# A conditioned transformer block: the lead-in reordered, its second group given float32 left rows, and the conditioning products moved ahead of the loop

**Profiler page.** How to read it: one execution, slowest core, us unless ns; L and a number is a source line. 1 busy time by engine, 2 the same in 40 slices (tenths; PEclk the granted TensorE clock), 3 DMA queues, 4 the chain that set the end, 5 groups by cost and what they waited for, 6 DMA issues and landing times.

```text
span 154.1 us, 4975 instructions
## 1 busy us (share of the span) xinstructions
PE 145.9 (95%) x1941; PEld 116.5 (76%) x1941; DVE 98.8 (64%) x290; ACT 91.6 (59%) x215; POOL 82.6 (54%) x238
## 2 busy tenths in 40 slices
PE   7988798999999999999999999999999999999992
PEld 2666566687877778788878887776799889888882
DVE  6579899478698698898788888863263443111102
ACT  3057975477888585496477568558942652562240
POOL 7107741744685973682780883647658777412110
PEclk9999999999999999999999999999999999999999
DMA  2892350004720049100100000000000111110111
GB/s 72 245 268 56 96 189 4 22 16 137 195 79 18 19 98 210 34 7 4 28 5 4 24 7 0 6 0 4 0 0 4 40 40 38 43 38 0 38 38 38
DMA packets 11832, 8.35 MB, mean 54 GB/s; under 512 B 1097, under 2 KB 11138, under 8 KB 11810
## 3 DMA queue, kind: packets, MB, share of 16 engines
q1 hardware_dynamic: 11810, 8.05, 19.6%
HBM read 6.23 MB, written 1.20 MB: 48 GB/s over the span
## 4 chain that ended last, share of the span: by engine, by line
PE 78%; DVE 12%; issue 2%; ACT 2%; DMA 2%; SPq 2%; ACTq 0%; DVEq 0%
PE upper L1224 13%; PE upper L926 9%; PE lower L917 8%; PE upper L907 7%; PE lower L977 6%; PE upper L898 6%; PE upper L977 5%; PE upper L867 3%; DVE nm L725 3%; PE upper L933 2%; PE lower L954 2%; DVE nm L731 2%; DMA k<-kt 2%; PE lower L943 2%; PE upper L910 2%
## 5 line engine op out<-in xcount | busy, mean ns | idle before, releaser
L506 ACT ACTIVATE ex<-lower 128x1024 f32<-128x1024 f32 x32 | 31.0, 1020 | 23.0 <-PE lower L917 23.0
L725 DVE TENSOR_REDUCE nm<-upper 128x4 f32<-128x512 f32 x32 | 20.6, 685 | 6.6 <-PE upper L910 6.6
L1224 PE MATMUL upper<-w,hg 128*128 128x144 f32 (+2 forms) x160 | 21.3, 286 | 0.0
L1224 PEld LDWEIGHTS upper<-w,hg 128*128 128x128 f32 (+2 forms) x160 | 20.2, 189 | 0.6
L731 DVE TENSOR_REDUCE nm<-upper 128x8 f32<-128x1024 f32 x16 | 19.4, 1215 | 0.0
L556 ACT ACTIVATE hg<-lower 128x256 f32<-128x256 f32 (+1 forms) x21 | 7.9, 382 | 16.9 <-PE lower L978 16.7
L926 PE MATMUL upper<-ex,vp 128*32 128x128 f32 x512 | 17.3, 276 | 0.4 <-DVE nm L725 0.4
L372 POOL TENSOR_TENSOR km<-kt,few 128x768 f32<-128x768 f32 x6 | 8.8, 1468 | 15.2 <-ACT kt L528 15.2
L907 PE MATMUL upper<-km,qt 32*128 32x384 f32 x128 | 14.8, 531 | 1.1 <-DVE qa L739 0.6
L835 DVE TENSOR_TENSOR fr<-upper,gates 128x144 f32<-128x144 f32 x16 | 4.7, 305 | 16.3 <-PE upper L1224 16.2
L926 PEld LDWEIGHTS upper<-ex,vp 128*32 128x32 f32 x512 | 13.0, 109 | 2.6 <-issue 0.9
(11 more groups left out here) (161 smaller groups left out, 337.0 us busy)
## 6 DMA issues: line engine op xcount, KB each, us to landing
gates<-gate_d SPq DMA_DIRECT2D x1, 1152.0 KB, 7.4
out_x<-yo SPq DMA_DIRECT2D x7, 144.0 KB, 1.9
gates<-gate_d SPq DMA_DIRECT2D x1, 864.0 KB, 6.3
xs<-in_x SPq DMA_DIRECT2D x4, 144.0 KB, 2.6
xs<-in_x SPq DMA_DIRECT2D x2, 288.0 KB, 5.7
bl<-left_d SPq DMA_DIRECT2D x1, 512.0 KB, 4.9
qt<-kt SPq DMA_DIRECT2D x6, 64.0 KB
k<-kt SPq DMA_DIRECT2D x24, 9.0 KB
```

Source lines behind the costliest of these rows:

```text
L506: nc.scalar.activation(ex[:, b % 2, 2 * i:2 * i + 2, :], lower[:, 2 * i:2 * i + 2, :], ACT.Exp, scale=SCALE).then_inc(ex_ready, 1)
L725: nc.vector.tensor_reduce(nm[:, r, TILE * j + MROW:TILE * j + MROW + 4], bank(4 + j).rearrange("p (h m) -> p h m", h=4), AX.X, ALU.max, ne ...
L1224: mm = nc.tensor.matmul(bank(6 + b)[:, 0:D], hg[0:n, g % 2, c, b * N:(b + 1) * N], w2[0:n, c, :], start=(c == 0), stop=(c == NCH - 1))
```

**Timings so far.**

| | before |
|---|---|
| device time, median of three runs | 155.75 us (154.97 to 156.51) |
| profiled execution: its time, its span | 156.13 us, 154.1 us |
| busy in the span: TensorE, VectorE, ScalarE, GpSimd | 145.9, 98.8, 91.6, 82.6 us |
| TensorE busy in 5 us stretches from 0 to 40 us | 3.95, 4.59, 4.27, 4.00, 4.24, 5.00, 5.00, 5.00 us |
| VectorE busy in the same stretches | 3.50, 2.70, 4.88, 4.58, 4.62, 2.91, 3.96, 3.84 us |
| granted TensorE clock in all of them | 1.00 |

**Task.**

```python
def _ln(x):
    mu = jnp.mean(x, axis=-1, keepdims=True)
    var = jnp.mean(jnp.square(x - mu), axis=-1, keepdims=True)
    return (x - mu) * jax.lax.rsqrt(var + EPS)

def _modulate(x, shift, scale):
    return x * (1.0 + scale[:, None, :]) + shift[:, None, :]

def _attn(x, w_qkv, b_qkv, w_proj, b_proj):      # H = 16 heads of HD = 9
    ...
    scores = jnp.einsum('bhnd,bhmd->bhnm', q, k) * HD ** (-0.5)
    attn = jax.nn.softmax(scores, axis=-1)
    out = jnp.einsum('bhnm,bhmd->bhnd', attn, v)
    ...
# x: (16, 128, 144), t_emb: (16, 144), all float32
ada = jax.nn.silu(t_emb) @ w_ada + b_ada
shift_a, scale_a, gate_a, shift_f, scale_f, gate_f = jnp.split(ada, 6, axis=-1)
x = x + gate_a[:, None, :] * _attn(_modulate(_ln(x), shift_a, scale_a), w_qkv, b_qkv, w_proj, b_proj)
h = _modulate(_ln(x), shift_f, scale_f)
h = jax.nn.gelu(h @ w_fc1 + b_fc1, approximate=True) @ w_fc2 + b_fc2
return x + gate_f[:, None, :] * h
```

**Modification.** The first group goes batch by batch through statistics, normalising, turning and modulating, with the first batch turned ahead of the conditioning product; the two products of the silu go from VectorE to GpSimd, and the first conditioning weights are loaded from ScalarE's queue. For batch 0, keys and queries are computed ahead of the fourth heads. The second group (batches 2 and 3) takes the float32 pair for its left features, so the spreading of the left rows through TensorE (`spread`, `bl_first`) goes, and `left_parts` begins with the third group. The products for the gates and for the second half's modulation go out of units 0 and 1 of the loop and into the lead-in. Several memsets go from VectorE to GpSimd; VectorE normalises the second and third groups between the two halves of a row maximum, and the left rows are spread in two transfers, one for each half of the network. The loads on the queue are reordered. In the diff, lines of only "..." mark what is left out; all waits that only count differently are among it.

```diff
         gate_d = nc.dram_tensor("gate_d", [B, 2 * D], F32, kind="Internal").ap()
...
+            def left_rows_out(f):
+                sp.wait_ge(rows_ready, 2 * f + 2)
+                sp.dma_start(left_d[f], left_r[:, 2 * f * LEFT:2 * (f + 1) * LEFT]).then_inc(left_out[f], 16)
+
+            def left_rows_in(f):
+                src = left_d[f]
+                sp.wait_ge(left_out[f], 16)
+                sp.dma_start(bl[f][:, :, :], bass.AP(tensor=src.tensor, offset=src.offset,
+                             ap=[[0, P], [1, B * 2 * LEFT]])).then_inc(bl_in[f], 16)
+
             sp.dma_start(cs[:, :, :], cond).then_inc(cond_in, 16)
             x_load(0)
-            sp.dma_start(wa[:, :, 0:2 * D], w_ada[:, :, 0:2 * D]).then_inc(wa_in[0], 16)
             sp.dma_start(wm[:, C_K:C_Q], w_main[:, C_K:C_Q]).then_inc(wk_in, 16)
+            sp.wait_ge(wf_zero, 1)
             sp.dma_start(wf[0:2 * LEFT, :], w_few).then_inc(wf_in, 16)
+            sp.dma_start(few[:, :], masks).then_inc(few_in, 16)
             sp.dma_start(wm[:, C_Q:C_P], w_main[:, C_Q:C_P]).then_inc(wqv_in, 16)
             x_load(1)
-            sp.dma_start(few[:, :], masks).then_inc(few_in, 16)
+            sp.dma_start(wa[:, :, 2 * D:6 * D], w_ada[:, :, 2 * D:6 * D]).then_inc(wa_in[1], 16)
             x_load(2)
             left_rows_load(0, 0, C_P)
-            sp.dma_start(wa[:, :, 2 * D:6 * D], w_ada[:, :, 2 * D:6 * D]).then_inc(wa_in[1], 16)
             x_load(3)
+            left_rows_out(0)
             x_load(4)
             x_load(5)
             left_rows_load(1, C_P, C_F)
+            left_rows_in(0)
             sp.dma_start(wm[:, C_P:C_F], w_main[:, C_P:C_F]).then_inc(wp_in, 16)
 
-            sp.wait_ge(rows_ready, 4)
-            sp.dma_start(left_d, left_r[:, :]).then_inc(left_out, 16)
-            sp.wait_ge(left_out, 16)
-            sp.dma_start(bl[:, :, :], bass.AP(tensor=left_d.tensor, offset=left_d.offset,
-                         ap=[[0, P], [1, B * 4 * LEFT]])).then_inc(bl_in, 16)
+            left_rows_out(1)
+            sp.wait_ge(gates_copied, 1)
+            sp.dma_start(gate_d, gate_r[:, :]).then_inc(gate_out, 16)
             left_rows_load(2, C_F, WCOLS)
+            left_rows_in(1)
             sp.dma_start(wm[:, C_F:WCOLS], w_main[:, C_F:WCOLS]).then_inc(wh_in, 16)
...
-            sp.wait_ge(fourth_set, 1)
-            fourth_heads(2)
...
+            sp.wait_ge(gate_out, 16)
             gates_load(0, 0, 0, 4)
+            sp.wait_ge(fourth_set, 1)
+            fourth_heads(2)
...
+            nc.gpsimd.memset(wf[:, :], 0.0).then_inc(wf_zero, 1)
...
+            nc.gpsimd.memset(vp[:, :, :].rearrange("p r w -> p (r w)"), 0.0).then_inc(slots_set, 1)
+            pool.wait_ge(silu_step, 2)
+            nc.gpsimd.tensor_tensor(ct[:, 0, :], cs[:, 0, :], ce[:, 0, :], ALU.mult).then_inc(silu_ready, 1)
+            nc.gpsimd.tensor_tensor(ct[0:CBIAS, 1, :], cs[0:CBIAS, 1, :], ce[0:CBIAS, 1, :], ALU.mult).then_inc(silu_ready, 1)
+            pool.wait_ge(ones_set, 1)
+            for b in range(GB):
+                pool.wait_ge(ve_first, b + 1)
+                nc.gpsimd.tensor_tensor(rs[:, b:b + 1], ve[:, b:b + 1], mhalf[:, 0:1], ALU.pow).then_inc(rs_first, 1)
...
-            nc.gpsimd.memset(vp[:, :, :].rearrange("p r w -> p (r w)"), 0.0).then_inc(slots_set, 1)
+            pool.wait_ge(slots_set, 1)
+            for r in range(VRING):
+                nc.gpsimd.memset(slots(r)[:, :, :, HD], 1.0).then_inc(slots_set, 1)
...
-                ph, g, p, n = G // GROUPS, G % GROUPS, G % RING, G - 1
-                src, at_batch = (bl_first, g * GB - GB) if G <= FIRST // GB else (bl, g * GB)
-                shift, scale = 2 * ph * LEFT, (2 * ph + 1) * LEFT
-                sh = src[:, at_batch:at_batch + GB, shift:shift + LEFT]
+                ph, g, p, n = G // GROUPS, G % GROUPS, G % RING, G - 2
+                src = bl[ph][:, g * GB:(g + 1) * GB]
+                sh = src[:, :, 0:LEFT]
...
-            rstd(0)
             rstd(1)
-            pool.wait_ge(first_ready, 1)
-            left_parts(1)
+            weight_adds(0)
+            weight_adds(1)
             rstd(2)
-            for step in range(4):
-                weight_adds(step)
+            pool.wait_ge(bl_in[0], 16)
             left_parts(2)
+            weight_adds(2)
+            weight_adds(3)
...
+            act.dma_start(wa[:, :, 0:2 * D], w_ada[:, :, 0:2 * D]).then_inc(wa_in[0], 16)
...
-            nc.scalar.activation(mod[:, 1, :], bank(3)[:, 0:B], ACT.Copy, bias=1.0).then_inc(mod_ready, 1)
-            nc.scalar.activation(modl[:, 1, :], bank(3)[0:LEFT, B:2 * B], ACT.Copy, bias=1.0).then_inc(mod_ready, 1)
+            for q in range(2):
+                nc.scalar.activation(mod[:, q, :], bank(2 + q)[:, 0:B], ACT.Copy, bias=float(q)).then_inc(mod_ready, 1)
+            for q in range(2):
+                nc.scalar.activation(modl[:, q, :], bank(2 + q)[0:LEFT, B:2 * B], ACT.Copy, bias=float(q)).then_inc(mod_ready, 1)
...
+            def modulate_first(b, src):
+                act.wait_ge((xt_first, xt_done)[b], 1)
+                nc.scalar.activation(ht[:, 0, tok(b)], src, ACT.Identity, bias=mod[:, 0, b:b + 1],
+                                     scale=mod[:, 1, b:b + 1]).then_inc(ht_ready, 1)
+
+            def left_first(G, src):
+                for b in range(G * GB, (G + 1) * GB):
+                    nc.scalar.activation(hlf[0:LEFT, b * N:(b + 1) * N], src[:, tok(b)], ACT.Identity,
+                                         bias=modl[:, 0, b:b + 1], scale=modl[:, 1, b:b + 1]).then_inc(hlf_ready, 1)
...
             def first_copies(b, both, queries):
-
-                act.wait_ge((b0_done, q0_done)[b], b + 1)
-                both_copy(0, tok(b), both, b == 1).then_inc(both0_copied, 1)
                 act.wait_ge(q0_done, b + 1)
                 nc.scalar.activation(qt[:, 0, 0, tok(b)], queries, ACT.Copy).then_inc(q0_copied, 1)
+                act.wait_ge(b0_done, b + 1)
+                both_copy(0, tok(b), both, b == 1).then_inc(both0_copied, 1)
...
-            left_rows_copy(0, bank(0)[0:B])
             act.wait_ge(mod_ready, 4)
+            modulate_first(0, bank(1)[:, 0:N])
+            left_rows_copy(0, bank(0)[0:B, 448:448 + 2 * LEFT])
+            modulate_first(1, bank(2)[:, 0:N])
             act.wait_ge(few_in, 16)
-            modulate(0, bank(1))
             first_copies(0, bank(6)[:, 0:N], bank(7)[:, 0:N])
-            act.wait_ge(spread_done, 1)
-            nc.scalar.activation(bl_first[:, :, :].rearrange("p b w -> p (b w)"), bank(0)[:, 0:FIRST * 2 * LEFT],
-                                 ACT.Copy).then_inc(first_ready, 1)
             weight_casts(0)
             weight_casts(1)
-            first_copies(1, bank(3)[:, 0:N], bank(3)[:, N:2 * N])
-            left_rows_copy(1, bank(0)[0:B, P:P + 2 * LEFT])
+            first_copies(1, bank(3)[:, 0:N], bank(0)[:, 0:N])
+            act.wait_ge(gates_done, 1)
+            nc.scalar.activation(gate_r[:, :], bank(0)[0:B, N:N + 2 * D], ACT.Copy).then_inc(gates_copied, 1)
+            left_rows_copy(1, bank(0)[0:B, 416:416 + 2 * LEFT])
             modulate(1, bank(1))
-            left_copy(1)
+            act.wait_ge(hlf_zero, 2)
+            left_first(1, bank(2)[0:LEFT, 0:GT])
+            act.wait_ge(f1_mod_done, 1)
+            for q in range(2):
+                nc.scalar.activation(mod[:, 2 + q, :], bank(3)[:, 3 * N + q * B:3 * N + (q + 1) * B], ACT.Copy,
+                                     bias=float(q)).then_inc(mod_ready, 1)
             weight_casts(2)
-            weight_casts(3)
             exponents(0)
+            queries_copy(1)
             keys_copy(1)
-            queries_copy(1)
             modulate(2, bank(1))
             left_copy(2)
+            weight_casts(3)
+            act.wait_ge(mod_ready, 6)
...
-                if u == 0:
-                    act.wait_ge(gates_done, 1)
-                    nc.scalar.activation(gate_r[:, :], bank(7)[0:B, 0:2 * D], ACT.Copy).then_inc(gates_copied, 1)
-                if u == 1:
-                    act.wait_ge(f1_mod_done, 1)
-                    for q in range(2):
-                        nc.scalar.activation(mod[:, 2 + q, :], bank(7)[:, q * B:(q + 1) * B], ACT.Copy, bias=float(q))\
-                            .then_inc(mod_ready, 1)
-                    act.wait_ge(mod_ready, 6)
...
-            nc.vector.memset(hlf[0:2 * LEFT, :], 1.0).then_inc(set_by_dve, 1)
-            nc.vector.memset(wf[2 * LEFT:P // 2, :], 0.0).then_inc(set_by_dve, 1)
-            nc.vector.memset(wf[P // 2:P, :], 0.0).then_inc(set_by_dve, 1)
+            nc.vector.memset(hlf[0:2 * LEFT, :], 1.0).then_inc(hlf_zero, 1)
+            nc.vector.memset(hg[96:97, :, NCH - 1, :], 1.0).then_inc(set_by_dve, 1)
...
             nc.vector.reciprocal(ce[:, :, :], cr[:, :, :]).then_inc(silu_step, 1)
-            dve.wait_ge(silu_step, 2)
```

(213 more changed lines are left out.)

29 lines of the change are left out of this document (8 added, 21 removed).

**Predicted.** The loop was taken as bound by TensorE from about 25 us. An earlier start of the values (0.7 us) plus the loop's 1.2 us, less 0.2 us, gave a 1.7 us gain: 154.0 us, range 152.6 to 155.9 us.

**Outcome.** New time over old: 1.0169, so slower.

The changed kernel takes 159.45 us (median of five, 157.53 to 161.22) against 155.75 us before (154.97 to 156.51). The ratio is 1.0169, with an interval of 1.0119 to 1.0219. The ratios leave out the executions farthest above the fastest of the same kernel; the profiled one, of 160.79 us, is among them, and the others lost clock in the same way.

The account below looks back on a forecast made before the run.

Parts of the forecast that it names:

- the start of the values: Ahead of the loop: the values of batch 0 start at 24.0 us instead of 24.69, a gain of 0.7 us.
- Both move into a lead-in where TensorE has idle time.: Units 0 and 1: gate (1.07 us) and modulation products (0.5 us net) move out of the loop, saving about 1.6 us.
- What the loop keeps, 1.2 us: Loop: about 1.6 us from the moved products, less about 0.2 us each for value rows of batches 2 and 3.
- The 0.2 us that the left features of a batch's values cost more in float32: Loop: value rows of batches 2 and 3 take the float32 pair, costing about 0.2 us each.
- Batch 0 should reach its scores a microsecond earlier.: Lead-in: batch 0's scores come a microsecond earlier, but little of that lasts.
- The second maximum: VectorE before the loop: with normalising between its halves, the second row maximum ends hardly earlier than 19.57 us.
- The memsets taken off VectorE: Behind the second maximum: one memset of 0.48 us and three small ones go, together some 0.8 us.
- the way named for the other side: Load order: left weights land 2.6 us later, ScalarE's casts wait, 157.4 us; slower by over 1% had chance 0.12.
- the 0.2 us taken off for them: Scores of batch 4: transfers gathering the fourth heads may end last there, taking 0.2 us off the gain.

**Why the prediction was wrong.**

A gain of 1.7 us was forecast, 154.0 us with a range up to 155.9 us; the kernel takes 159.45 us. The main cause is TensorE's clock. The changed lead-in leaves TensorE waiting or on narrow work, and its granted clock falls from 1.00 to 0.50, from about 7.9 to 18.1 us in the profiled execution. All five timed executions of the changed kernel lost clock (means 0.966 to 0.988). With warm matmuls put into the waits of the lead-in, ten of ten kept it (0.998 or more), and the time was 156.88 us: of the 3.7 us between the medians at least 2.6 go with the clock. With only the two removed warm matmuls put back, the five executions that kept the clock took 156.22 to 156.49 us and the five that lost it 158.15 to 160.99 us. So the new order itself costs 0.4 to 1.0 us at full clock, where a gain was forecast; how much of the 1.0 us belongs to the added warm matmuls is not separated. In the terms of the forecast, the start of the values, put at 0.7 us earlier, came 5.4 us later in the profiled execution (30.05 against 24.69 us).

- **The clock was taken as given.** The forecast read 1.00 in every stretch of the kernel before and did not ask what held it there. The change takes two warm matmuls (512 columns wide, computing nothing) out ahead of the first keys, and it puts a wait, of 0.95 us in the profiled execution, ahead of the conditioning products, which are only 16 and 32 columns wide. Neither by itself keeps the clock when it is undone. With the two put back alone, the clock still fell in five of ten executions; with three more at the start alone, in six of eleven; and the kernel before without its two lost clock in six of ten, for 0.65 us. In a trace with three more at the start that wait is gone, and the clock falls all the same, at about 10.5 us. Which of the waits brings it down, or whether the narrow products do, is left open; filling the waits held it. The Trainium skill, page "TensorE: Matmul & The Clock Gate", section "HAM oscillation — how this bites in real kernels", tells of waits between bursts of matmuls that bring the clock to half for the next burst. The trace agrees only in part: its clock falls to 0.50 behind waits of TensorE, but the longest of them is 0.95 us, and narrow products stand between that wait and the fall.
- **"Both move into a lead-in where TensorE has idle time."** This step, on the products for the gates and for the second half's modulation, failed for the latter even at full clock. The modulation products run between the turning of the first maxima and the scores of batch 1, which stand behind them in TensorE's program: these start at 17.59 us instead of 15.99 us with the clock held, and 0.8 of these 1.6 us are the products, since from the turning to these scores it is 1.03 us with them and 0.23 us with them moved back. With the waits filled and these products moved back into unit 1, the values start 0.57 us earlier and the median is 156.43 against 156.88 us; but the lead is gone in the traces by the scores of batch 8, and the intervals overlap, so what it is worth in the end is not shown. What the gate products cost in the lead-in was not tried.
- **What the loop keeps, 1.2 us.** With the clock held, unit 0 without the gate product gave back 1.04 us, as forecast (3.31 against 4.35 us). Unit 1 without the modulation products gave back nothing, 5.83 us in both, where 0.5 us had been forecast: where the products had been, TensorE now waits for GpSimd, which masks keys (1.47 us), adds weights and splits two sets of left parts in a row, until 34.50 us. The 0.2 us that the left features of a batch's values cost more in float32 was right (0.41 against 0.23 us). So this term, at 1.0 us, was nearly met.
- **"Batch 0 should reach its scores a microsecond earlier."** With the waits filled and the clock held they start 0.7 us later, at 11.83 us, and the added warm matmuls can have a part in that. The conditioning products now wait for the first batch's turning, and so for the arrival of x, its statistics and its normalising: they start at 6.74 us instead of 5.98. The fourth heads' keys are computed last, and the scores wait for them (0.26 us). With the waits filled, the turning behind the products again, and three fewer warm matmuls, the kernel took 155.78 us, the time of before.
- **The values of batch 0 at 24.0 us, 0.7 us earlier.** At full clock, with the waits filled, they start at 26.50 us, 1.8 us later. The second maximum was forecast to end hardly earlier than 19.57 us; it ended at 21.71 us, 2.1 us later, behind the later scores and with 0.53 us of normalising between its halves. The memsets taken off VectorE did shorten what follows, but half of it was lost again, since the value copy that the shifted scores of batch 1 wait for now stands behind a set of statistics: from the keys' end to the values it is 2.5 instead of 2.9 us.
- **What did not happen.** The left weights land later, 4.8 us after their issue instead of 2.9, but no cast waits for them, so the way named for the other side was not the one; nor does its 157.4 us follow from its 2.6 us alone, which added to 154.0 us give 156.6 us. The scores of batch 4 do not wait for the transfers of the fourth heads with the clock held, so the 0.2 us taken off for them were not needed.

The change was not worthless. With the clock held and the first turning behind the products it equals the kernel before (155.78 us). Putting the modulation products back into unit 1 may be worth some tenths of a us more; the two together were not tried.

**What to carry to other kernels.**

Before work is reordered at the head of a kernel, look for matmuls that compute nothing: they may be what keeps TensorE's clock, as two of them did here in part, and the granted clock that the profile shows is a result of the order, not a constant. They are not free where they end late: fifteen at the start put the first turning from 6.43 to 7.26 us in one trace. A wait of one engine is not free room for any work: it is room only for what stands at that place of its program, and what is put ahead of a needed result can delay it. Work taken out of a full stretch comes back only as far as the next engine in line keeps up.

**What was not expected of the hardware.**

The clock is not the same from one execution to the next. The changed kernel with two warm matmuls put back took 156.22 to 156.49 us in five executions with the clock at 0.999 or more and up to 160.99 us in the five where it fell (0.966 to 0.987): one program, and up to 4.8 us between its executions.

The clock fell without any long wait. In the changed kernel no wait of TensorE between the warm matmuls and the fall is longer than 0.95 us, and TensorE reads busy for all of the stretch from 7 to 8 us, at whose end it falls, with narrow products.

The first row of warm matmuls reads 1.00 in the granted clock and yet runs slowly: in the changed kernel the first nine start about 0.43 us apart, while in the kernel with the waits filled two at 9.15 us take 0.43 us in the chain of waits, about 0.21 us each. The moment from which they are fast differs from one trace to the next, though these rows begin alike at 1.05 us: about 4.4 us in the changed kernel, about 4.0 us with the waits filled, and in the kernel before none of the twelve is fast, so they take 5.09 us there and 4.43 us in the changed kernel. So the wait behind them differs as well. In the first microseconds the durations say more than the clock column.
